# Where SyncE issues the x1 and mask loads among the loads of layer 1

**Profile.** One profiled execution on the slowest core, in us unless ns is written; L12 is line 12 of the kernel. 1 busy time (PEld: TensorE's weight loads), 2 busy tenths in 40 slices (PEclk: granted clock), 3 DMA queues, 4 the chain that ended last, 5 costly groups with the idle time before them and its releaser, 6 DMA issues.

```text
span 3417.2 us, 110043 instructions
## 1 busy us (share of the span) xinstructions
PE 3239.2 (95%) x35734; PEld 2766.7 (81%) x35734; DVE 2733.3 (80%) x6181; ACT 2708.7 (79%) x3852; POOL 708.6 (21%) x1547
## 2 busy tenths in 40 slices
PE   5769999999999996999999999999999999999999
PEld 4658999999999995887887887887887887887887
DVE  5546777777777774888888888888888888888887
ACT  4436777777777775998998998998998998998997
POOL 1324454555555551000000000000000000000000
PEclk8889999999999998999999999999999999999999
DMA  5558888889798864114114113114114113213211
GB/s 194 162 177 240 265 238 265 259 245 276 229 276 247 257 200 115 59 51 99 52 57 99 52 58 93 56 52 99 58 51 95 55 58 90 60 52 87 69 52 36
DMA packets 506580, 447.27 MB, mean 131 GB/s; under 512 B 52849, under 2 KB 462961, under 8 KB 490097
## 3 DMA queue, kind: packets, MB, share of 16 engines
q1 hardware_dynamic: 506480, 446.25, 45.0%
HBM read 325.72 MB, written 120.32 MB: 131 GB/s over the span
## 4 chain that ended last, share of the span: by engine, by line
PE 58%; issue 3%; DVE 0%; DMA 0%; ACT 0%; SPq 0%; POOL 0%; DVEq 0%; POOLq 0%
PE l_blocks_ L1734 27%; PE l_av_ L1750 15%; PE l_scores_ L1718 14%; PE l_misc_ L1765 2%; PE l_misc_ L1759 0%; DMA l_keys_<-kept_stacks 0%; ACT l_t_ L1810 0%; DVE l_pt_ L1869 0%; POOL l_rstd_ L1696 0%; SPq L1603 0%; DMA l_q_<-kept_stacks 0%; DVE l_t_ L1858 0%; ACT l_pt_ L1815 0%; DVE l_z_ L1891 0%; SPq L1610 0%
## 5 line engine op out<-in xcount | busy, mean ns | idle before, releaser
L1858 DVE CUSTOM_DVE_ANT_0 l_t_<-l_scores_,l_mask_ 128x1024 f32<-128x1024 f32 x1024 | 1221.7, 1213 | 40.5 <-DMA l_mask_<-kept_mask 18.4
L1734 PE MATMUL l_blocks_<-c_ident,l_t_ 128*128 128x128 f32 x8192 | 1177.7, 276 | 36.7 <-DVE l_pt_ L1869 33.1
L1734 PEld LDWEIGHTS l_blocks_<-c_ident,l_t_ 128*128 128x128 f32 x8192 | 923.4, 141 | 299.9 <-ACT l_pt_ L1815 177.5
L1810 ACT ACTIVATE l_t_<-l_t_,l_neg_max_ 128x2048 f32<-128x2048 f32 x512 | 1023.8, 2000 | 24.0 <-DVE l_neg_max_ L1864 24.0
L1815 ACT ACTIVATE l_pt_<-l_blocks_ 128x512 f32<-128x512 f32 x1536 | 855.4, 592 | 233.2 <-PE l_blocks_ L1734 233.0
L1718 PE MATMUL l_scores_<-l_keys_,l_q_ 96*128 96x512 f32 x2048 | 734.7, 440 | 22.7 <-DMA l_keys_<-kept_stacks 20.8
L1750 PE MATMUL l_av_<-l_pt_,l_v_ 128*32 128x128 f32 x16384 | 558.6, 278 | 0.0
L490 PE MATMUL l_av_<-l_xv_,l_pt_ 128*128 128x128 f32 x4096 | 524.8, 277 | 0.0
L1869 DVE COPY l_pt_<-l_blocks_ 128x512 f32<-128x512 f32 x512 | 354.1, 692 | 194.0 <-PE l_blocks_ L1734 192.9
L583 ACT ACTIVATE l_pt_<-l_blocks_ 128x512 f32<-128x512 f32 x512 | 291.9, 596 | 271.3 <-PE l_blocks_ L478 271.3
L490 PEld LDWEIGHTS l_av_<-l_xv_,l_pt_ 128*128 128x128 f32 x4096 | 493.4, 194 | 0.0
(11 more groups left out here) (79 smaller groups left out, 2272.3 us busy)
## 6 DMA issues: line engine op xcount, KB each, us to landing
l_adj_<-adj SPq DMA_DIRECT2D x128, 1024.0 KB, 5.8
l_mask_<-kept_mask SPq DMA_DIRECT2D x128, 512.0 KB, 3.4
kept_stacks<-l_qk_ SPq DMA_DIRECT2D x384, 128.0 KB, 3.1
kept_xt<-l_prep_ SPq DMA_DIRECT2D x127, 256.0 KB, 6.0
l_q_<-kept_stacks SPq DMA_DIRECT2D x1536, 16.0 KB, 1.6
l_keys_<-kept_stacks SPq DMA_DIRECT2D x96, 256.0 KB, 5.3
l_q_<-kept_xt SPq DMA_DIRECT2D x128, 128.0 KB, 2.2
kept_x1v<-l_x1v_ SPq DMA_DIRECT2D x128, 128.0 KB, 3.5
```

The costliest lines, as they stand in the source:

```text
L1734: last = nc.tensor.transpose(blocks[:, (g % 2) * BANK + k * P:(g % 2) * BANK + (k + 1) * P], t[:, h, m * P:(m + 1) * P], c["ident"][:])
L1810: nc.scalar.activation(t[:, h, :], t[:, h, :], ACT.Exp, bias=neg_max[:, h:h + 1], accum_out=row_sum[p][:, h:h + 1]).then_inc(prob_done, 1)
L1858: nc.vector.tensor_tensor_reduce(out=t[:, h, cols], in0=scores[:, cols], in1=mask[p][:, cols], scale=1.0, scalar=-3.0e38, op0=ALU.add, op1 ...
```

**Starting point.**

| what | value |
|---|---|
| time, median of 3 runs | 3417.22 us (3415.06 to 3419.98) |
| the profiled execution: time / span | 3419.12 us / 3417.2 us |
| PE busy | 3239.2 us (95%) |
| DVE busy | 2733.3 us (80%) |
| ACT busy | 2708.7 us (79%) |
| POOL busy | 708.6 us (21%) |
| mean granted TensorE clock | 0.975 |
| q1, all the data transfers | 446.25 MB, 45.0% of 16 engines |

**Task.**

```python
mask = jnp.where(adj[0] == 0, jnp.float32(NEG), jnp.float32(0.0))
qkv = x @ in_proj_w.T + in_proj_b
q, k, v = (heads(t) for t in jnp.split(qkv, 3, axis=-1))
scores = jnp.einsum('bhnd,bhmd->bhnm', q, k) / jnp.sqrt(jnp.float32(D)) + mask[None, None]
attn = jax.nn.softmax(scores, axis=-1)
out = jnp.einsum('bhnm,bhmd->bhnd', attn, v).transpose(0, 2, 1, 3).reshape(B, N, E)
x = _layernorm(x + (out @ out_w.T + out_b))
```

**Patch.** In every step of SyncE in layer 1, the load of x1 is issued ahead of the loop over the heads, and the load of the mask inside that loop, ahead of the last head's q and keys. Before, both stood behind the whole loop. The waits and the bytes of each load are what they were.

```diff
                     if not (static(i) and i < LAG):
                         store(i - LAG, (p - LAG) % 2)
+                    load_x1(i, p)
                     for h in range(HEADS):
+                        if h == HEADS - 1 and not (static(i) and i >= TILES - 2):
+                            load_mask(i + 2, p)
                         if not (static(i) and i == TILES - 1):
                             load_q(i + 1, h)
                         if load_after:
                             load_keys(b + 1, h)
-                    load_x1(i, p)
-                    if not (static(i) and i >= TILES - 2):
-                        load_mask(i + 2, p)
                     if first_of and not (static(b) and b == 0):
                         load_v(b)
```

**Predicted.** TensorE was taken to set the pace at 15.80 us a tile; at seven graph ends 6.7 us would go and 2.7 us come back, so 7 x 4.0 = 28 us off 3417.22 us gives 3389 us, range 3372 to 3402.

**Outcome.** Run time went down by 0.84%.

The changed kernel takes 3387.61 us (median of 5 runs, 3384.62 to 3396.21) against 3417.22 us: the ratio is 0.9916 (95% interval 0.9902 to 0.9929), 29.6 us less. The profiled execution took 3396.21 us (span 3394.3 us) and is the longest of the five. In it layer 1 scored its first head at 1326.4 us, where the one of before did at 1321.2 us, so 5 us of its length are from ahead of the change.

What follows compares the result with a forecast made beforehand.

Steps and rivals of the forecast that it cites:

- excess of a graph's end: Layer 1, step with the next graph's keys: 22.53 us against TensorE's 15.80 us in an ordinary tile, 6.7 us more.
- The slower clock: TensorE after its 2 to 3 us wait for the fourth head's keys; counted with that wait in 2.7 us a graph.
- case for slower: Graph ends: first three heads' keys a microsecond or so late each, fourth 4 us or more; 3426 us, chance of slower 0.03.
- the mask's place the only brake: Graph ends: mask ahead of the fourth head's keys makes TensorE wait 2 to 3 us, leaving 4.0 of 6.7 us gained.

**Why the time fell by 29.6 us, and where the prediction was right and wrong.**

The main cause: at each of the seven graph ends (the tile in which the next graph's keys are loaded) TensorE no longer waits for VectorE. Before, x1 was queued behind twelve key loads of 256 KB; GpSimd's residual waited for it; the root that the norm needs stood behind the residual in GpSimd's program; VectorE waited for the root with its next copy behind that wait; and TensorE waited for the copy, 4.7 us each time and 33.1 us in all, with a granted clock of 0.50 to 0.59 in the 3 us behind each wait. With x1 issued first these waits are zero. That the chain runs this way was shown from three sides. The mask's move alone put 0.5 MB more ahead of x1 and made the kernel slower, 3433.9 us against 3417.5 us, with TensorE's waits at 44.8 us. Swapping root and residual on GpSimd, with every load where it was, gave 3382.8 us. And x1's move alone gave 3387.8 us, as much as the full change (3387.7 us beside it).

Point by point:

- The prediction said that an ordinary tile is bound by TensorE, at 15.80 us, and does not change. Right: it takes 15.81 us in both traces, although SyncE now waits for VectorE in most tiles before it issues the mask (118 times, 156.6 us); nothing on TensorE's path needed those loads so early.
- It put the excess of a graph's end at 6.7 us and the most to be gained at 7 x 6.7 = 47 us, for 3370 us. The bound was well placed: with x1 issued first, the mask left behind the keys, and SyncE's loop over the graphs written out so that its program never jumps back at a graph's end, the time is 3369.6 us, 45.9 us below the kernel before in the same runs. The kernel before was not run with its loop written out, so how much of this writing out would give without x1's move is open.
- It said that 2.7 us of this would be given back at each end by the fourth head's keys, queued behind the mask's 0.52 MB, for a gain of 4.0 us a graph and 3389 us. The sum came out: 4.2 us a graph and 3387.6 us. The wait is there, 1.6 to 1.9 us at the five ends where SyncE's loop jumps back and about 1 us at the other two. But part of the 2.7 us was something else. The slower clock that the prediction counted behind the wait came at only one of the seven ends of the profiled execution, where it was 0.71 in the next 3 us and the graph took some 1.6 us more than the ones beside it; at the others it stayed at 1.00, and when the changed kernel was profiled once more it was 1.00 at all five ends with a jump. A wait of 0.4 to 0.7 us for the first head's keys came at six ends, where x1 ahead of them lets them be issued some 0.5 us later; the prediction had this only in its case for slower. That 2.7 us came out so near is in part luck.
- The step that failed is the one that made the mask's place the only brake. The prediction never looked at SyncE beyond the last key load. In the changed kernel SyncE's step there takes 22.6 to 23.1 us at five of the seven ends and 16.2 and 16.5 us at the other two. With x1's move alone TensorE waits at those five ends for the next tile's q, 9.5 us in all, so that leaving the mask behind the keys brought nothing (3387.8 against 3387.7 us). The kernel with only GpSimd's order swapped has such waits too, 7.6 us in all. There SyncE, once it has issued everything, does not come back to its next store and the loads behind it for some 7 us. Only with SyncE's loop over the graphs written out do the two orders part: 3369.6 us with the mask behind, 3378.4 us with it ahead. In this kernel, then, the mask's move neither helps nor is seen to hurt; it costs 8.8 us once SyncE comes in time.

What exactly SyncE waits for at the jump back was not measured by itself. Shown is that the gap goes with the jump: it stands at the five ends that have one and not at the first and the last, which have the same loads, and goes from all five when the loop is written out. Two packets of the instruction queue lie around the gap, that queue has 54 packets in the whole written-out kernel and 74 in the looped one, and SyncE came back some 2 us after the transfers of keys and mask had drained. The Trainium skill, in "Runtime: NRT & Kernel Launch", section "Instruction fetch mechanics", says that instructions are fetched by DMA and in sequence, and that a taken jump out of what is held stalls the engine for a fetch; the trace agrees with that, and SyncE is 6 us late here. That it takes this long because about 1.3 of the 3.7 MB of keys and mask were still to be moved when the jump came is possible, but no run took those loads away at a jump.

The position of x1 in the queue sets when it lands: 1.8 us after its issue where nothing is ahead of it, 6.2 us behind the keys. "DMA: Bandwidth & Descriptors" in the Trainium skill, section "Queues, rings and completion order", has it that each DMA engine takes the descriptors of a ring in their order; the trace agrees with that.

**What to carry to other kernels.**

Look for small loads behind large ones in one engine's order of issue, and follow who waits for them to the end: here 64 KB of x1 that were needed two tiles later held TensorE up for 4.7 us, because an engine with 79% of its time free did the thing that nobody was waiting for before the thing that was. Where a chain crosses such an engine, its order of work is worth as much as the order of the loads; one swap of two lines on GpSimd gave 34.7 us, against 29.6 us for the change. When one brake is taken off, look for the next one at the same place before pricing the rest: the mask's price was zero with SyncE late and 8.8 us without.

**What the runs showed of the hardware that was not expected.**

- A jump back in SyncE's program with about 1.3 MB of its loads still to be moved made it about 6 us late: with x1's move alone its steps there took 22.3 to 23.3 us with the loop and 15.96 to 16.51 us with it written out.
- Issuing right behind the key loads took longer: 0.93 us for the mask in the changed kernel and 1.08 and 1.39 us in the two with the loop written out, against 0.35 us in an ordinary tile; before, it was x1's issue there that took 0.96 us, and the mask's behind it 0.42 us. Why was not tested.
- TensorE was at the lower clock after each of the seven idle times of 4.5 to 5.2 us (granted 0.50 to 0.59 in the 3 us behind them). After idle times of 1.6 to 1.9 us it mostly kept the higher one (granted 1.00), but not always: of two of 1.74 us in one execution, one was followed by 1.00 and the other by 0.71 over 3 us.
